# Experts' tokens packed in 35 tiles of 128 rows, weights in a ring addressed by a register, sums in two tables, and a new sort of the edges

## The chip, the cores and the metric

The kernel runs on one core of one Trainium2 chip. The metric is the device time of one execution in microseconds (us). A core has five engines that run their own instruction streams and meet at semaphores: PE (matrix products and transposes), DVE (elementwise work and reductions), ACT (activations and scaled copies), POOL (which also issues the indirect transfers, gathers and adds by a list of row numbers) and SP (which issues most of the other transfers). Each engine takes its instructions in the order in which they stand. All transfers share 16 DMA engines.

## The reference, cut to what matters

A graph layer over 1250 nodes and 21250 edges is followed by a layer of 16 experts.

```python
x = x + gnn(layernorm(x), src, dst, ...)      # per edge: gather xs[dst], weigh, segment_sum by src
y = layernorm(x)                               # 1250 rows of 512
gates = softmax(y @ w_gating)                  # 16 experts, the two best of each row are kept
# each expert takes at most 312 tokens, in order of the rows, first choices first
expert_inputs = einsum('bnd,bnec->ebcd', y, dispatch)
hidden = relu(einsum('ebcd,edh->ebch', expert_inputs, w1))      # 512 -> 256
expert_outputs = einsum('ebch,ehd->ebcd', hidden, w2)           # 256 -> 512
x = x + einsum('ebcd,bnec->bnd', expert_outputs, combine)       # two scaled rows a token at most
```

All of it is in float32.

## The kernel before

The program is written out by hand: the instructions of each engine stand in a list, and waits on semaphores (`wait_ge`) order them against the others. `wait_if` leaves out a wait that is always fulfilled.

**The sort** (`tile_step` on DVE, `lane_distance` and `lane_step` on ACT, `invert` on PE). The edges are ordered by the bucket of their source node into tiles of 128 slots. For each of 170 columns of 125 edges, a one-hot row of the lane (`lane_oh`, 128 wide) and a one-hot row of the tile (`tile_oh`, 188 wide, holding the edge's number) are made, and PE multiplies them, so that the edge's number lands at (lane, tile). Five columns make a step, 34 in all. In the first 8 (`FULL`) DVE makes both one-hots; after that ACT makes three lanes of five by two activations (distance, then 1 minus it, cut at zero), and DVE two lanes and five tiles. At the end DVE adds two halves of the number (L955) and writes the list `idx_all` (L956). Meanwhile the layer norm's rows are projected (`project`) and stored as the node table.

**The message loop** (`gather_rec`, `gather_xg`, `messages` and others) takes half a tile-group of 4 tiles at a time: POOL gathers the edges' records, then the nodes' rows by the records; PE, ACT and DVE make messages and sum them into `agg`.

**The node products and the gating.** Sums are multiplied by the layer's weights, x is updated and stored in the table `sum_tab`, the second layer norm's rows are stored as `y_tab`; logits, maxima and counts give each token its place, and by a product of one-hots the lists `eidx` (which row to gather for a place), `sidx` (where to add it) and `egate` (by what to scale it).

**The experts.** Each of 16 experts has three tiles of 104 places, filled or not. POOL's `gather_tokens(e)` fetches three tiles of rows of `y_tab`; PE's `tokens_T(e)` transposes them (12 transposes, L1420), DVE copies them to SBUF, PE multiplies them by the first weights (L1433), ACT cuts at zero (L821), PE multiplies by the second weights (L1448), ACT (L828) and DVE scale, and POOL's `add_rows(e)` adds the rows to `sum_tab` with three indirect transfers (L613), after the adds of the expert before have landed, since a row can occur twice. SP loads the weights of expert e + 2 when expert e is done. At the end one transfer copies `sum_tab` to the output (L469). A product in float32 shows as two records in the trace, a transpose as one.

## Time and profile before

| what | value |
| --- | --- |
| device time, median of 3 (lowest to highest) | 932.67 us (932.11 to 934.51) |
| the profiled execution: its own time, its span | 937.53 us, 935.8 us |
| busy: PE, DVE, POOL, ACT | 84%, 75%, 56%, 45% of the span |
| sort, until the list is used by the first gather | 0 to 121 us |
| message loop, first product to last sum | 142 to 642 us |
| node products and gating, until the first token gather | 642 to 734 us |
| experts, until the copy to the output is issued | 734 to 925.5 us |
| copy to the output | 925.5 to 935.8 us |

The span runs from the first to the last instruction of the profiled execution. The rows below count in us from its start. A row of the order of time gives start, duration, engine, line, operation and tiles, and in brackets how long the engine stood idle before it and what ended that. A landing time of a transfer runs from the start of its issue to its arrival.

### The profile page before, as it was taken

The page shows a single profiled execution, that of the slowest core. Times are in us where ns is not written, and L with a number is a line of the kernel's source. Part 1 is how long each engine was busy: PE and PEld are TensorE (multiplying, and loading weights), DVE is VectorE, ACT ScalarE, POOL GpSimd, SP SyncE. Part 2 cuts the span into 40 slices and gives each one's busy share as a digit, 9 for nine tenths or more (in the row PEclk, how much of TensorE's full clock was granted, in tenths as well). Part 3 has the DMA queues.
Part 4 walks back from the last instruction along what each step waited for, and adds up shares of the span by engine and source line. Part 5 has one row for each costly group of instructions (what it writes and reads, how often), then busy time and mean ns, then how long its engine had stood idle before and what let it go on. Part 6 is the DMA issues. An engine that isn't in the chain of part 4 may idle for free.

```text
span 935.8 us, 15439 instructions
## 1 busy us (share of the span) xinstructions
PE 782.0 (84%) x3857; PEld 411.0 (44%) x3857; DVE 699.6 (75%) x2063; ACT 417.6 (45%) x1070; POOL 528.0 (56%) x538
## 2 busy tenths in 40 slices
PE   0485519999999999999999999998955599998992
PEld 0462214444444444444444444445744455555650
DVE  9989927999999999999999999996745212121210
ACT  0358715555655555655656655554352021211120
POOL 4620047777777777777777777730000357767762
PEclk9989968999999999999999999999977599999997
DMA  9129713333333334333333333350222269888886
GB/s 216 36 77 252 227 51 97 97 98 111 111 111 97 96 99 113 110 105 97 96 107 105 115 100 96 97 103 12 66 79 66 66 155 222 224 215 198 206 177 152
DMA packets 55626, 113.71 MB, mean 122 GB/s; under 512 B 11646, under 2 KB 24146, under 8 KB 55261
## 3 DMA queue, kind: packets, MB, share of 16 engines
q0 software_dynamic: 31472, 72.02, 30.9%
q1 hardware_dynamic: 23567, 41.09, 15.1%
q8 instruction: 17, 0.28, 0.1%
q10 hardware_dynamic: 552, 0.17, 0.1%
q14 instruction: 18, 0.15, 0.1%
HBM read 87.36 MB, written 23.82 MB: 119 GB/s over the span
## 4 chain that ended last, share of the span: by engine, by line
DVE 44%; issue 18%; PE 14%; DMA 11%; POOL 7%; DVEq 4%; ACT 1%; POOLq 0%; SPq 0%; ACTq 0%
DMA sum_tab<-shared,sidx 8%; DVE work L980 6%; DVE shared L988 5%; DVE work L992 5%; DVE work L986 5%; POOL sum_tab L613 5%; DVE region L1013 5%; DVE shared L942 3%; DVE shared L983 2%; PE ps L1275 2%; PE ps L1289 2%; DVE shared L999 2%; DVE shared L940 2%; DVE onehot L1022 1%; DMA shared<-y_tab,eidx 1%
## 5 line engine op out<-in xcount | busy, mean ns | idle before, releaser
L564 POOL DMA_INDIRECT shared<-node_tab,work x185 | 177.6, 960 | 61.2 <-issue 54.6
L1289 PE MATMUL ps<-shared,onehot 128*64 128x256 f32 x1480 | 200.6, 391 | 12.3 <-ACT shared L735 9.6
L1275 PE MATMUL ps<-wf,work 128*128 128x512 f32 x370 | 204.7, 635 | 6.2 <-DVE work L966 5.5
L735 ACT ACTIVATE shared<-shared,work 128x128 f32<-128x128 f32 x555 | 176.7, 390 | 69.9 <-DVE shared L983 69.9
L554 POOL DMA_INDIRECT work<-edge_tab,idx x144 | 146.8, 1020 | 55.3 <-issue 30.8
L1289 PEld LDWEIGHTS ps<-shared,onehot 128*64 128x64 f32 x1480 | 93.9, 136 | 155.6 <-issue 127.8
L1013 DVE TENSOR_TENSOR region<-region,ps 128x512 f32 x185 | 128.6, 695 | 0.4 <-DVE region L1013 0.4
L600 POOL DMA_INDIRECT shared<-y_tab,eidx x48 | 48.2, 1004 | 131.3 <-DVE eidx L1152 113.2
L988 DVE TENSOR_TENSOR shared<-ps,shared 128x384 f32<-128x384 f32 x185 | 105.0, 567 | 0.0
L613 POOL DMA_INDIRECT sum_tab<-shared,sidx x48 | 77.4, 1613 | 44.2 <-DMA sum_tab<-shared,sidx 23.4
L554 POOL DMA_INDIRECT work<-edge_tab,idx_all x41 | 42.7, 1041 | 80.8 <-DVE idx_all L956 68.6
L1448 PE MATMUL ps<-we,region 128*104 128x512 f32 x192 | 85.7, 596 | 0.5 <-ACT region L821 0.5
L983 DVE TENSOR_TENSOR shared<-ps,shared 128x256 f32<-128x256 f32 x185 | 80.1, 433 | 6.7 <-PE ps L1277 6.6
L715 ACT COPY work<-ps 128x128 f32<-128x128 f32 x47 | 12.5, 265 | 159.5 <-PE ps L1259 159.5
L1163 DVE COPY region<-ps 128x416 f32<-128x416 f32 x48 | 25.8, 585 | 72.9 <-PE ps L1420 72.6
L1275 PEld LDWEIGHTS ps<-wf,work 128*128 128x128 f32 x370 | 56.2, 191 | 47.5 <-issue 38.7
L1433 PE MATMUL ps<-region,we 128*128 128x312 f32 x256 | 72.2, 437 | 0.8 <-DVE region L1163 0.8
L1022 DVE TENSOR_SCALAR onehot<-iota_f,work 128x64 f32<-128x64 f32 x185 | 66.2, 359 | 6.4 <-DMA work<-edge_tab,idx_all 6.4
L1277 PE MATMUL ps<-bf_split,ones 128*128 128x512 bf16 x185 | 70.7, 382 | 0.0
L980 DVE TENSOR_SCALAR work<-shared,work 128x128 f32<-128x128 f32 x185 | 65.4, 353 | 4.2 <-DMA shared<-node_tab,work 4.2
L1172 DVE TENSOR_SCALAR shared<-ps,egate 104x512 f32<-104x512 f32 x16 | 12.0, 751 | 74.3 <-PE ps L1448 74.3
L992 DVE SCALAR_TENSOR_TENSOR work<-shared,work 128x128 f32<-128x128 f32 x185 | 66.6, 360 | 0.0
(230 smaller groups left out, 1143.6 us busy)
## 6 DMA issues: line engine op xcount, KB each, us to landing
we<-in_L_ffn_w_dram SPq DMA_DIRECT2D x32, 512.0 KB, 5.6
region<-zero SPq DMA_DIRECT2D x1, 5120.0 KB, 32.0
shared<-node_tab,work POOLq DMA_INDIRECT x185
out_dram<-sum_tab SPq DMA_DIRECT2D x1, 2500.0 KB, 9.9
edge_tab<-shared SPq DMA_DIRECT2D x1, 2380.0 KB
work<-edge_tab,idx POOLq DMA_INDIRECT x144, 2.4
x<-in_x_dram SPq DMA_DIRECT2D x1, 2240.0 KB
node_tab<-tab_sb SPq DMA_DIRECT2D x10, 224.0 KB
```

The lines of the kernel that those rows point to most:

```text
L554: nc.gpsimd.indirect_dma_start(rec[:, m4, t, :], None, edge_tab, bass.IndirectOffsetOnAxis(ap=which[:, t:t + 1], axis=0)).then_inc(s_recin ...
L564: nc.gpsimd.indirect_dma_start(xg[:, slot, :, :].rearrange("p a c -> p (a c)"), None, node_tab, bass.IndirectOffsetOnAxis(ap=rec_u[:, m4, ...
L613: nc.gpsimd.indirect_dma_start(sum_tab, bass.IndirectOffsetOnAxis(ap=sidx[:, SJ * e + j:SJ * e + j + 1], axis=0), yo[:, b, j, :], None, co ...
L735: ins = nc.scalar.activation(msg[:, t, 5 + i, :], msg[:, t, 8, :], ACT.Copy, scale=rec[:, m4, t, R_U + i:R_U + i + 1])
L980: v.tensor_scalar(dot[:, 0, :], xs[:, 1, :], u[:, R_U:R_U + 1], None, ALU.mult).then_inc(s_dot, 1)
L983: v.tensor_tensor(m[:, 0:9:8, :], W[:, 0:2, :], xs[:, 0:1, :].broadcast_to([128, 2, C]), ALU.mult).then_inc(s_sc, 1)
L988: v.tensor_tensor(m[:, 1:4, :], W[:, 3:4, :].broadcast_to([128, 3, C]), xs[:, 1:4, :], ALU.mult)
L992: link3 = v.scalar_tensor_tensor(dot[:, 2, :], xs[:, 3, :], u[:, R_U + 2:R_U + 3], dot[:, 1, :], ALU.mult, ALU.add)
L1013: v.tensor_tensor(to, to, ps[:, 2 + t, :], ALU.add).then_inc(s_acc, 1)
L1275: mm(ps[:, t % 2, :], h[:, b, 128 * t:128 * t + 128], wf2[:].rearrange("p g c -> p (g c)"), start=True, stop=False)
L1289: ins = mm(ps[COLS * half:COLS * half + COLS, 2 + t, 256 * part:256 * part + 256], lanes, msg[:, t, 4 * half + 2 * part:4 * half + 2 * par ...
L1448: ins = mm(ps[0:SP, 5 + j, :], hT[:, a, SP * j:SP * j + SP], we2[:, b, a, :], start=a == 0, stop=a == 1)
```

## The change

The kernel has about 120 more lines. Most buffers become pieces of one tensor `big`, so that space is shared between stages.

- **Experts.** The places of all experts are packed one after the other; each expert's share is rounded up to tiles of 128, so that 35 tiles (`ETILES`) hold every case. A table `at_expert` says where in `big` the weights of a tile's expert lie; PE loads it into a register for each tile (`hidden_of`) and reads the weights at that address. For tile p, in the texts below, T is `tokens_T(p)` (four transposes), H is `hidden_of(p)` (four products of 256 columns, now tokens by weights), R is `hidden_T(p)` (two transposes of the cut result), O is `outs(p)` (two products of 512 columns). ACT cuts (`relu`) and scales (`scale`), DVE copies (`copy_xd`, `copy_hT`).
- **Weights.** A ring of 14 places; the weights of experts 3 and 4 are loaded in the sort, 0 to 2 in the message loop, 5 to 9 after the rows of `y_tab`, 10 to 13 when the lists are ready, 14 and 15 when places come free.
- **Sums.** Even tiles add to one table (which holds x), odd tiles to another (which starts at zero). An add waits for the add two tiles before it, in the same table. At the end both tables are read back (`load_back`), summed on DVE in five pieces and stored.
- **Sort.** ACT makes all five lanes of the later 26 steps, each by one Sign activation; the sign's steps are turned into one-hots at the end by one more product on PE (`step_diff`). The counting rows come from POOL as float32, without DVE's conversion (L849). The edges' unit vectors are made on DVE between the 8 first and the 26 later steps instead of on POOL; ACT takes copies of weights from POOL. At the loop's start the second batch of records is gathered ahead of the first batch of nodes.
- **Gating.** A scan over the experts' tile counts gives the first place of each expert; place and tile are taken out of the number by bit operations.

```diff
-KS_ACT = 3
+KS_ACT = 5
...
+TB = 128
+EMOST = -(-CAP // TB)
+ETILES = (2 * N + NE * (TB - 1)) // TB
+ESLOT = 4 * HID + 2 * D
+ESLOTS = 14
+EBASE = 3584 - ESLOT
...
+        def load_back(eng, b):
+            eng.wait_ge(s_added[b], 16 * ((ETILES + 1 - b) // 2))
+            eng.wait_ge(s_eo, ETILES)
+            for n in range(NC // 2):
+                for rows in (slice(0, SPLIT), slice(SPLIT, P)):
+                    eng.dma_start(back[rows, b, 2 * n:2 * n + 2, :],
+                                  add_tab[b][2 * P * n:2 * P * n + 2 * P, :].rearrange(
+                                      "(c p) d -> p c d", p=P)[rows]).then_inc(s_back[n], 16)
...
+            def load_expert(e):
+                at = EBASE + ESLOT * ((e + 1) % ESLOTS)
+                sp.dma_start(part_of_big(at, 4 * HID).rearrange("p (a h) -> p a h", a=4),
+                             we1_in[e:e + 1, :, :].rearrange("o (a p) h -> p (o a) h", p=128)).then_inc(s_we[e], 16)
...
+            sp.wait_ge(s_acc, HALF * PEEL)
+            for e in range(3):
+                load_expert(e)
...
+                sp.dma_start(add_tab[1][0:N, :].rearrange("(c p) d -> p c d", p=P)[rows],
+                             zero[rows].unsqueeze(1).broadcast_to([rows.stop - rows.start, NC, D])).then_inc(s_sums, 16)
...
+            for e in range(5, 10):
+                load_expert(e)
+            sp.wait_ge(s_at, 1)
+            sp.wait_ge(s_eidx, 1)
+            for e in range(10, 14):
+                load_expert(e)
+            for e in (14, 15):
+                sp.wait_ge(s_eo, EMOST * (e - ESLOTS + 1))
+                load_expert(e)
+            load_back(sp, 0)
+            for n in range(NC // 2):
+                sp.wait_ge(s_total, n + 1)
+                for rows in (slice(0, SPLIT), slice(SPLIT, P)):
+                    sp.dma_start(out[2 * P * n:2 * P * n + 2 * P, :].rearrange("(c p) d -> p c d", p=P)[rows],
+                                 back[rows, 0, 2 * n:2 * n + 2, :]).then_inc(s_outst, 16)
+            sp.wait_ge(s_outst, 16 * NC)
...
             gather_rec(0, 0, 0, 0)
+            gather_rec(1, 1, 0, 0)
             for b in range(2):
                 pool.wait_ge(s_tabst[b], 32 * (NC // 2))
             gather_xg(0, 0, 0, 0)
-            gather_rec(1, 1, 0, 0)
...
+            def gather_tokens(p):
+                wait_if(pool, s_xdT, p - 2)
+                nc.gpsimd.indirect_dma_start(
+                    xd[:, p % 3, :], None, y_tab,
+                    bass.IndirectOffsetOnAxis(ap=eidx[:, p:p + 1], axis=0)).then_inc(s_xdin[p % 3], 16)
+            def add_rows(p, b):
+                pool.wait_ge(s_yo, p + 1)
+                wait_if(pool, s_added[b], 16 * (p // 2))
+                nc.gpsimd.indirect_dma_start(
+                    add_tab[b], bass.IndirectOffsetOnAxis(ap=sidx[:, p:p + 1], axis=0),
+                    yo[:, b, :], None, compute_op=ALU.add).then_inc(s_added[b], 16)
...
+            for p in range(ETILES):
+                add_rows(p, p % 2)
+                if p + 3 < ETILES:
+                    gather_tokens(p + 3)
...
+                nc.scalar.copy(wf2[:, part, :], wf2_raw[:, first + odd:first + 2 * C:2])
...
+            def lane_step(j, b):
...
+                for k in range(KS):
+                    ins = nc.scalar.activation(lane_oh[:, b, k, :], iota_f[0:P, 0:128], ACT.Sign,
+                                               bias=lane_half[:, bass.ds(KS * (FULL + j) + k, 1)])
+                ins.then_inc(s_laneoh, 1)
+            with act.Fori(0, (STEPS - FULL) // 2) as i:
+                for b in range(2):
+                    lane_step(2 * i + b, b)
+            act.wait_ge(s_invmm, STEPS)
+            nc.scalar.copy(idx_f[:], ps[:, 1, 0:2 * WIDE]).then_inc(s_steps, 1)
...
+            def relu(p, b):
+                act.wait_ge(s_hid, p + 1)
+                wait_if(act, s_hT, p - 1)
+                nc.scalar.activation(hs[:, b, :], ps[:, 2 + b, 0:HID], ACT.Relu).then_inc(s_hs, 1)
+            def scale(p, b):
+                act.wait_ge(s_eo, p + 1)
+                wait_if(act, s_added[b], 16 * (p // 2))
+                nc.scalar.activation(yo[:, b, :], ps[:, 5 + b, :], ACT.Copy, scale=egate[:, p:p + 1]).then_inc(s_yo, 1)
+            relu(0, 0)
+            act.wait_ge(s_egate, 1)
+            for p in range(ETILES):
+                if p + 1 < ETILES:
+                    relu(p + 1, (p + 1) % 2)
+                scale(p, p % 2)
+            load_back(act, 1)
...
-            link(v.tensor_copy(iota_f[:], iota_i[:]))
...
+            link(v.reciprocal(nrm[:, 2, :], nrm[:, 1, :]))
...
+            v.tensor_tensor(rec_all[:, :, R_U:R_U + 3], ev, nrm[:, 2, :].unsqueeze(2).broadcast_to([P, EC, 3]),
+                            ALU.mult).then_inc(s_recv, 1)
...
+            dve.wait_ge(s_slots, 1)
+            parts = ps[:, 3, 0:2 * WIDE].rearrange("p (t w) -> p w t", w=2)
+            link(v.tensor_copy(idx_f[:, 0:WIDE], parts[:, 1, :]))
+            v.scalar_tensor_tensor(idx_all[:, 0:WIDE], parts[:, 0, :], float(EC), idx_f[:, 0:WIDE],
+                                   ALU.mult, ALU.add).then_inc(s_idx, 1)
...
+            link(v.tensor_scalar(tiles_i[:, 0, :], tiles_f[:, 0, :], float(CAP), float(TB - 1), ALU.min, ALU.add))
+            link(v.tensor_scalar(tiles_i[:, 1, :], tiles_i[:, 0, :], 7, None, ALU.arith_shift_right))
+            link(v.tensor_scalar(tiles_f[:, 1, :], tiles_i[:, 1, :], 1.0, float(TB), ALU.max, ALU.mult))
...
+            link(v.tensor_scalar(place_i[:, 1, :, :], place_i[:, 0, :, :], 127, None, ALU.bitwise_and))
+            link(v.tensor_scalar(place_i[:, 2, :, :], place_i[:, 0, :, :], 7, None, ALU.arith_shift_right))
...
+            def copy_xd(p):
+                dve.wait_ge(s_xdT, p + 1)
+                wait_if(dve, s_hid, p - 1)
+                v.tensor_copy(xdT[:, p % 2, :], ps[:, p % 2, :]).then_inc(s_xdTsb, 1)
+            def copy_hT(p):
+                dve.wait_ge(s_hT, p + 1)
+                wait_if(dve, s_eo, p - 1)
+                b = p % 2
+                v.tensor_copy(hT[:, b, :, :].rearrange("p a n -> p (a n)"), ps[:, 4, HID * b:HID * b + HID]).then_inc(s_hTsb, 1)
...
+                to = back[:, 0, 2 * n:2 * n + 2, :]
+                dve.wait_ge(s_back[n], 64)
+                v.tensor_tensor(to, to, back[:, 1, 2 * n:2 * n + 2, :], ALU.add).then_inc(s_total, 1)
...
+            pe.wait_ge(s_steps, 1)
+            mm(ps[:, 3, 0:2 * WIDE], step_diff[:], idx_f[:], start=False, stop=True).then_inc(s_slots, 1)
...
+            def tokens_T(p):
+                pe.wait_ge(s_xdin[p % 3], 16 * (p // 3 + 1))
+                wait_if(pe, s_xdTsb, p - 1)
+                for m in range(4):
+                    ins = nc.tensor.transpose(ps[:, p % 2, C * m:C * m + C], xd[:, p % 3, C * m:C * m + C], ident[:])
+                ins.then_inc(s_xdT, 1)
+            def hidden_of(p):
+                if p < NE:
+                    pe.wait_ge(s_we[p], 32)
+                pe.wait_ge(s_xdTsb, p + 1)
+                wait_if(pe, s_hs, p - 1)
+                at = nc.values_load_multi_w_load_instructions(
+                    at_expert[0:1, p:p + 1], engines=[mybir.EngineType.PE], min_val=EBASE,
+                    max_val=EBASE + ESLOT * (ESLOTS - 1), skip_runtime_bounds_check_because=EWITHIN)[1][0]
+                for m in range(4):
+                    ins = mm(ps[:, 2 + p % 2, 0:HID], xdT[:, p % 2, C * m:C * m + C], big[:, bass.ds(at + HID * m, HID)],
+                             start=m == 0, stop=m == 3)
+                ins.then_inc(s_hid, 1)
+                return at
+            def hidden_T(p):
+                pe.wait_ge(s_hs, p + 1)
+                wait_if(pe, s_hTsb, p - 1)
+                for a in range(2):
+                    ins = nc.tensor.transpose(ps[:, 4, HID * (p % 2) + 128 * a:HID * (p % 2) + 128 * a + 128],
+                                              hs[:, p % 2, 128 * a:128 * a + 128], ident[:])
+                ins.then_inc(s_hT, 1)
+            def outs(p, at):
+                pe.wait_ge(s_hTsb, p + 1)
+                wait_if(pe, s_yo, p - 1)
+                for a in range(2):
+                    ins = mm(ps[:, 5 + p % 2, :], hT[:, p % 2, a, :], big[:, bass.ds(at + (4 * HID + D * a), D)],
+                             start=a == 0, stop=a == 1)
+                ins.then_inc(s_eo, 1)
...
+            tokens_T(0)
+            pe.wait_ge(s_at, 1)
+            at = hidden_of(0)
+            tokens_T(1)
+            hidden_T(0)
+            pe.wait_ge(s_egate, 1)
+            for p in range(ETILES):
+                at_next = hidden_of(p + 1) if p + 1 < ETILES else None
+                if p + 2 < ETILES:
+                    tokens_T(p + 2)
+                outs(p, at)
+                if p + 1 < ETILES:
+                    hidden_T(p + 1)
+                at = at_next
```

**The order on POOL in the expert stage**, where it begins: gathers of tokens and adds, before the change.

```order
L600 DMA shared<-y_tab,eidx 104x512 [waits s_yst0,s_yst1,s_eidx,s_xgin0]
L600 DMA shared<-y_tab,eidx 104x512 x5
L600 DMA shared<-y_tab,eidx 104x512 [waits s_xdT,s_sums,s_sidx]
L600 DMA shared<-y_tab,eidx 104x512 x2
L613 DMA sum_tab<-shared,sidx 1562x512 [waits s_yoa] x2
L613 DMA sum_tab<-shared,sidx 1562x512 [waits s_yov]
L600 DMA shared<-y_tab,eidx 104x512 [waits s_xdT]
L600 DMA shared<-y_tab,eidx 104x512 x2
L613 DMA sum_tab<-shared,sidx 1562x512 [waits s_yoa,s_added0]
L613 DMA sum_tab<-shared,sidx 1562x512 [waits s_yoa]
```

And with the change:

```order
L662 DMA big<-y_tab,eidx 128x512 [waits s_yst0,s_yst1,s_eidx,s_xgin0]
L662 DMA big<-y_tab,eidx 128x512 x2
L670 DMA add_tab<-big,sidx 1378x512 [waits s_yo,s_sums,s_sidx]
L662 DMA big<-y_tab,eidx 128x512 [waits s_xdT]
L670 DMA add_tab<-big,sidx 1378x512 [waits s_yo]
L662 DMA big<-y_tab,eidx 128x512 [waits s_xdT]
L670 DMA add_tab<-big,sidx 1378x512 [waits s_added0,s_yo]
L662 DMA big<-y_tab,eidx 128x512 [waits s_xdT]
```

Before, three gathers stand between three adds and the next three, and two experts' gathers ahead of the first add beside a third; now three gathers stand ahead, and then an add and a gather take turns.

**The order on PE in the expert stage**, in the middle: before, the second expert's first products (L1433), the transposes of the next tokens (L1420), and the second products (L1448).

```order
L1433 MATMUL ps<-region,we 128x312 [waits s_hT]
L1433 MATMUL ps<-region,we 128x312 x3
L1420 MATMUL ps<-ident,shared 128x104 [waits s_xdTsb,s_xdin0]
L1420 MATMUL ps<-ident,shared 128x104 x3
L1420 MATMUL ps<-ident,shared 128x104 [waits s_xdTsb]
L1420 MATMUL ps<-ident,shared 128x104 x3
L1420 MATMUL ps<-ident,shared 128x104 [waits s_xdTsb]
L1420 MATMUL ps<-ident,shared 128x104 x3
L1448 MATMUL ps<-we,region 104x512 [waits s_yoa,s_hT]
L1448 MATMUL ps<-we,region 104x512
L1448 MATMUL ps<-we,region 104x512 [waits s_yoa]
```

With the change, from the end of H of one tile: T of the next tile, O of the tile before (L1553), R (L1544), and the register load of the next H.

```order
L1534 MATMUL ps<-big 128x256
L1521 MATMUL ps<-ident,big 128x128 [waits s_xdTsb,s_xdin0]
L1521 MATMUL ps<-ident,big 128x128 x3
L1553 ISA [waits s_hTsb]
L1553 MATMUL ps<-big 128x512
L1553 ISA
L1553 MATMUL ps<-big 128x512
L1544 MATMUL ps<-ident,big 128x128 [waits s_hTsb,s_hs]
L1544 MATMUL ps<-ident,big 128x128
L1530 TENSOR_LOAD at_expert [waits s_hs,s_xdTsb,s_we3]
```

T of tile p + 2 still stands ahead of O of tile p, and the unit is a tile now, where it was an expert with three tiles.

**The order on ACT in the later steps of the sort**: before, one activation over three lanes (L705) and three distances (L695) a step.

```order
L705 ACTIVATE shared<-shared 125x384 [waits s_invmm]
L695 ISA [waits s_laneoh]
L695 ACTIVATE shared<-iota_f,lane_neg 125x128
L695 ISA
L695 ACTIVATE shared<-iota_f,lane_neg 125x128
L695 ISA
L695 ACTIVATE shared<-iota_f,lane_neg 125x128
L702 REGISTER_ALU
L704 REGISTER_ALU [waits s_labs]
```

With the change, five activations (L768) a step, each with its bias from a column given by a register:

```order
L768 ISA [waits s_invmm]
L768 ACTIVATE big<-iota_f,big 125x128
L768 ISA
L768 ACTIVATE big<-iota_f,big 125x128
L768 ISA
L768 ACTIVATE big<-iota_f,big 125x128
L768 ISA
L768 ACTIVATE big<-iota_f,big 125x128
L768 ISA
L768 ACTIVATE big<-iota_f,big 125x128
```

The wait for the distances is gone; the wait for PE to free the buffer remains.

## Rows read from the trace of the kernel before

**Rows 1.** Busy time of the engines in two stretches (us, PE, PEld, DVE, ACT, POOL).
```profile
core 0: us, PE busy (x) PEld busy (x) DVE busy (x) ACT busy (x) POOL busy (x), PEclk, DMA share, GB/s
190.00:300.00 110.00, 106.20 (x544) 47.48 (x544) 110.00 (x339) 64.18 (x176) 81.97 (x87) 1.00 0.38 106
...
760.00:800.00 40.00, 40.00 (x155) 23.13 (x154) 9.35 (x16) 8.51 (x15) 28.34 (x23) 1.00 0.88 220
```

**Rows 2.** Order of time, one expert's pass from 762 us on.
```profile
762.04 5.32 PE L1448 MATMUL ps<-we,region 128*104 128x512 f32 x12
...
763.97 0.69 ACT L828 ACTIVATE shared<-ps,egate 104x512 f32<-104x512 f32 x1 [2.36 <-PE ps L1448]
...
767.03 1.63 POOL L613 DMA_INDIRECT sum_tab<-shared,sidx  x1 [3.00 <-DMA sum_tab<-shared,sidx]
...
768.97 1.61 POOL L613 DMA_INDIRECT sum_tab<-shared,sidx  x1 [0.31 <-issue]
...
772.60 5.32 PE L1448 MATMUL ps<-we,region 128*104 128x512 f32 x12
```

**Rows 3.** Order of time, the first add of the stage.
```profile
753.60 0.69 ACT L828 ACTIVATE shared<-ps,egate 104x512 f32<-104x512 f32 x1 [2.42 <-PE ps L1448]
...
754.60 1.66 POOL L613 DMA_INDIRECT sum_tab<-shared,sidx  x1 [5.64 <-ACT shared L828]
```

**Rows 4.** Landing times of token gathers (y_tab), in 733-741, 890-896 and 750-765.
```profile
DMA to landing us min/median/max: 3.4/3.5/4.4
...
DMA to landing us min/median/max: 4.2/4.3/5.1
...
DMA to landing us min/median/max: 5.6/6.0/6.1
```

**Rows 5.** Landing times of the last four adds (sum_tab), in 912-922.
```profile
DMA to landing us min/median/max: 4.6/5.0/5.2
```

**Rows 6.** Order of time, the first token gather.
```profile
733.93 1.00 POOL L600 DMA_INDIRECT shared<-y_tab,eidx  x1 [113.18 <-DVE eidx L1152]
```

**Rows 7.** Busy time and PE's granted clock (third from the end) around a late gather.
```profile
855.00:858.00 3.00, 0.23 (x2) 0.14 (x2) 0.00 (x0) 0.43 (x1) 2.39 (x3) 0.95 1.02 301
858.00:860.00 2.00, 2.00 (x13) 2.00 (x13) 1.04 (x2) 0.00 (x0) 1.39 (x3) 0.50 1.11 230
860.00:862.00 2.00, 2.00 (x6) 0.92 (x5) 0.73 (x2) 0.00 (x0) 0.97 (x1) 0.72 0.97 244
```

**Rows 8.** Order of time, the transposes behind that gather.
```profile
857.86 2.34 PE L1420 MATMUL ps<-ident,shared 104*128 104x104 f32 x12 [2.77 <-DMA shared<-y_tab,eidx]
```

**Rows 9.** Order of time, one later step of the sort.
```profile
111.74 0.99 ACT L695 ACTIVATE shared<-iota_f,lane_neg 125x128 f32<-125x128 f32 x3
111.88 0.98 PE L1213 MATMUL ps<-shared 125*128 125x376 bf16 x5 [0.85 <-DVE shared L942]
...
113.16 1.29 DVE L942 TENSOR_SCALAR shared<-iota_f,tile_f,edge_w 125x188 f32<-125x188 f32 x4
...
113.72 0.98 PE L1213 MATMUL ps<-shared 125*128 125x376 bf16 x5 [0.86 <-DVE shared L942]
```

**Rows 10.** Order of time, the start of the message loop.
```profile
121.29 1.23 POOL L554 DMA_INDIRECT work<-edge_tab,idx_all  x1 [68.63 <-DVE idx_all L956]
122.82 0.95 POOL L554 DMA_INDIRECT work<-edge_tab,idx_all  x1 [0.30 <-issue]
...
130.63 0.94 POOL L564 DMA_INDIRECT shared<-node_tab,work  x1 [4.37 <-issue]
...
144.46 0.42 DVE L983 TENSOR_TENSOR shared<-ps,shared 128x256 f32<-128x256 f32 x1 [6.08 <-PE ps L1277]
```

**Rows 11.** Order of time, DVE before the sort.
```profile
2.03 5.72 DVE L849 CAST iota_f<-iota_i 128x256 f32<-128x256 int32 x1
...
30.15 1.21 DVE L902 RECIPROCAL shared<-shared 125x170 f32<-125x170 f32 x1
```

**Rows 12.** Transfers by line: the copy to the output (KB, us to landing).
```profile
out_dram<-sum_tab SPq DMA_DIRECT2D x1, 2500.0 KB, 9.9
```

More of the change, by code:

```diff
@@ L57 @@
 CAP = min(N, N * 4 // NE)
-SJ = 3
-SP = CAP // SJ
 HID = 256
+TB = 128
[4 more added lines that the diff above has]
+EBASE = 3584 - ESLOT
+EWITHIN = "a place in the ring of experts' weights, worked out from a count of at most 15"
 LN2 = float(np.log(2.0))
@@ L540, in _ @@
[L540 to L543 removed]
+            g_.tensor_copy(rec_all[:, :, R_W], ew)
+            g_.tensor_copy(rec_all[:, :, R_DST].bitcast(I32), dst_i).then_inc(s_recw, 1)
@@ L646, in _ @@
             nc.scalar.activation(nrm[:, 1, :], nrm[:, 0, :], ACT.Sqrt).then_inc(s_sqrt, 1)
+            act.wait_ge(s_win, 16 * 7)
+            for part, (first, odd) in enumerate(((0, 0), (2 * C, 0), (0, 1), (2 * C, 1))):
+                nc.scalar.copy(wf2[:, part, :], wf2_raw[:, first + odd:first + 2 * C:2])
+            both = 1.0 / np.sqrt(2.0 * C) / np.sqrt(float(C))
+            for kind, odd, scale in ((0, 0, Y0), (0, 1, Y1 / np.sqrt(3.0)), (1, 0, Y1), (1, 1, Y0)):
+                nc.scalar.mul(w1[:, kind, odd, :], w1_raw[:, kind, odd, :], float(scale * both))
+            nc.scalar.mul(w2[:], w2_raw, float(1.0 / np.sqrt(float(C))))
             act.wait_ge(s_stats, 1)
@@ L1210, in invert @@
                     pe.wait_ge(s_laneoh, s - FULL + 1)
+                bank = 1 if lanes_of_act else 3
                 for k in range(KS):
-                    first, last = isinstance(s, int) and s == k == 0, isinstance(s, int) and s == STEPS - 1 and k == KS - 1
-                    ins = mm(ps[:, 1, 0:2 * WIDE], lane_oh[:, b, k, :], tile_oh[:, b, k, :].bitcast(BF16),
-                             start=first, stop=last)
+                    ins = mm(ps[:, bank, 0:2 * WIDE], lane_oh[:, b, k, :], tile_oh[:, b, k, :].bitcast(BF16),
+                             start=isinstance(s, int) and s in (0, FULL) and k == 0,
+                             stop=isinstance(s, int) and s == STEPS - 1 and k == KS - 1)
                 ins.then_inc(s_invmm, 1)
@@ L1451, in _ @@
-            for e in range(NE):
-                expert(e, e % 2)
+            def tokens_T(p):
[17 more added lines that the diff above has]
+                return at
```

500 lines of the change are left out of this document (222 added, 278 removed).

## Prediction

> **What bounds the kernel now.** I read the stages first, by the busy time of each engine in a stretch [rows 1]: in the message loop DVE is busy 110.00 of 110 us, in the expert stage PE is busy 40.00 of 40. The change does not touch the message loop's body, so only the stages before and after it can move. One pass of an expert in order of time [rows 2] shows two chains of about equal length: the second products start at 762.04 and again at 772.60, 10.56 us apart, and PE has no pause in it; and POOL issues three adds 1.94 us apart and then waits 3.00 us for them to land before the next three. The landing times of the gathers [rows 4] and of the adds [rows 5] say what each indirect transfer takes when little else is moving.
>
> **The expert stage: who waits for whom.** PE's own work for one tile at full clock is 0.48 us for T (12 transposes of 104 columns took 2.34 at half clock [rows 7, 8], so four of 128 take 0.96 there and 0.48 at full), 1.77 for O (12 records in 5.32 [rows 2], four of them in one O), as much for H, which has as many columns, and 0.2 for R, together 4.2 us, 35 times: 147 us in place of 16 times 10.56. That would be a gain. But POOL's order decides it. `add_rows(p)` waits for the scaled rows of tile p, and `gather_tokens(p + 3)` is queued behind it; PE's T(p + 3) waits for that gather, and T(p + 3) stands ahead of O(p + 1) on PE. So one turn is: O(p), ACT's scale, POOL's add, POOL's gather, its landing, T(p + 3), O(p + 1). The same order of POOL stands in the kernel before, but there a gather has more than an expert's pass of 10.56 us to arrive; now it has one tile's 4.2.
>
> The turn, step by step: from the start of O to the start of the scaling 1.93 (762.04 to 763.97); scaling 0.69 [rows 2]; to POOL's issue 0.31 (753.60 + 0.69 to 754.60 [rows 3]); add and the gap behind it 1.94 (767.03 to 768.97 [rows 2]); gather to landing L; 0.13 until PE starts (an estimate: less than the 0.3 of POOL's gaps); T 0.48. That is 5.48 + L. The rows bound L: 3.4 for the first gathers with idle queues, 4.2 to 5.1 late in the stage, 5.6 to 6.1 at most, early in it [rows 4]. Here each gather comes 1.94 behind an add in the same queue, and an add needs 4.6 to 5.2 [rows 5]; if they share the engines in order the gather lands no earlier than 2.7 to 3.3 after its own start plus its own bytes. I take L = 3.8, near the low end, since nearly all weights are there by then. So 9.28 us at full clock.
>
> The Trainium skill puts a lower price on L: by "DMA: Bandwidth & Descriptors", Anatomy of one DMA, a transfer of this kind costs about 2.0 us and its bytes at 436 KB a us, an estimate of 2.6 for 256 KB. With it the turn would be 8.1 and the whole some 40 us shorter; the trace has no gather under 3.4, so the sum goes by the trace.
>
> PE then stands still for about 5.5 us of each turn. What such a gap does to its clock is seen once: PE waited 2.77 us for a gather until 857.86 [rows 8], the granted clock fell to 0.50 (1.2 GHz) for 858 to 860 and averaged 0.72 over 860 to 862 [rows 7], so about 3.3 us of work ran at half clock before it was back at 2.4 GHz. If each turn costs that once, T and the next 2.3 us, in O, run at half clock: 0.96 + 2.94 in place of 2.25, so 1.65 more. The bounds are 0 (the clock holds) and 2.25 (T and O wholly at half clock). I take 10.9 us for a turn. H(p + 2), R, the register load and DVE's copies lie beside the landing and cost nothing as long as they stay under some 6 us (H at half clock takes 3.5).
>
> The stage in sum: before, from the first gather at 733.93 [rows 6] to the end of the span at 935.8, 201.9 us. After: first gather to first scaling, 19.7 before (753.60 [rows 3]), 18 now since one gather and not three is waited for, though weight loads are under way; 32 turns of 10.9, 349; then H, two O and the copies between, 6; scaling, issue and landing of the last add, 6; and the end. There 5 MB are read back, summed and 2.5 MB stored, where one copy of 2.5 MB took 9.9 us [rows 12]: between two and three times that, 20 to 30, I take 25. Sum 404, so 202 us more.
>
> **The front.** DVE loses its conversion of 5.72 us at 2.03 and the reciprocal of 1.21 ahead of the sort [rows 11]; inputs and the nine copies that ACT takes over come in between, so 5 us less (bounds 0 and 7). In the sort's 26 later steps a step is 1.84 (111.88 to 113.72), DVE's five and two one-hots; five alone are 1.6 (four in 1.29), and ACT's five Signs 1.6 (three in 0.99) [rows 9]: 6 us less, nothing if ACT's five are slower than that, 10 if DVE alone counts. The six operations on the unit vectors now stand on DVE in the middle of the sort: 3 us more (1.2 for the reciprocal alone to 7.3 for six like it). ACT's copy, one more product on PE and DVE's second operation at the end: 1.5 more (0 to 3, by lengths as in [rows 9]). At the loop's start the first gather is issued at 121.29, the node rows at 130.63, the first product with them starts at 144.46 [rows 10], 23.2 later, held up by the second batch of records, which is issued last. Now eight record gathers come first (1.25 each with the gap, after the first: 121.29 to 122.82 for that one, then 0.95 and 0.3 [rows 10]), then four of nodes, the last landing some 3.6 behind its start [rows 4]: 18 us, 5 less. Together 11.5 less. In the gating stage some twelve more short DVE operations stand in the chain, 0.1 to 0.4 each (0.42 for 256 columns [rows 10]): 2.4 more. Loads of 3 MB moved into the message loop and the zeros for the second table lie beside DVE's 110 of 110 [rows 1] and cost nothing there; if they slowed the loop's gathers, DVE would wait for them, a few us for 3 MB at the 9.9 us of 2.5 MB [rows 12].
>
> **Sum.** 935.8 + 202 - 11.5 + 2.4 = 1128.7 for the span. The profiled execution took 937.53, 1.7 over its span, and the median of the runs is 4.9 below it: 1125 us.
>
> **Rivals.** *The clock holds*, the gaps being too short in most turns: 9.28 a turn, 52 us less, 1073. For it speaks that PE works 4.2 us in each turn; against it the fall after 2.77 us [rows 7, 8]. The Trainium skill ("TensorE: Matmul & The Clock Gate", HAM oscillation) says of a loop that waits for a transfer in each pass that the clock falls in each pass; by it all of T and O would be slow, 19 us more than my sum. *The gather really queues behind the add*: L of 6 as in [rows 4] behind other traffic, 13.1 a turn, 1195. Against it speaks that the queues are nearly empty. *PE stays the bound and the kernel gets faster*: if the gather of tile p + 3 were not held back by the add of tile p, a tile would take 4.2, the stage 18 + 32 x 4.2 + 37 = 189, the whole 910. The point where it decides is a turn of 4.9 us (201.9 + 9.1 = 18 + 32 P + 37); since 5.48 is spent without any landing at all, only another order on POOL could do it. *The waits for an earlier add of the same table* (two tiles back) take 5.2 + 0.69 + 0.31 for two tiles, 3.1 a tile, and are hidden in every case; they would give 910 as well.
>
> **How the numbers follow.** My forecast (turns of 10 to 12, 1095 to 1160) 0.58; the clock holds 0.22; the gather queues 0.15; faster 0.03; about the same 0.02. A measurement of this kernel tells some 0.3% from no change. The range takes the first rival nearly down to L = 3.4 with it (1060) and most of the second (1185). Faster 0.03, same 0.01, slower 0.96.
>
> **What would show it.** In the profile after: POOL's adds and gathers in turn, each gather right behind an add, about 10.9 us from one add to the next; PE's largest wait is T for the gather; PE busy well under half in the stage, the clock at 0.5 in part of it. The first record gather comes at about 114 instead of 121, the first message 18 us later, the first token gather at about 725. Wrong would be: a turn under 5, PE without waits, gathers issued ahead of the adds; a front that gained nothing; or an end that takes much longer than 25 us.

## The result, and the profile after

The changed kernel takes 1155.22 us (median of 4 runs, 1153.87 to 1158.06), the kernel before 932.39 beside it: ratio 1.2386, 95% interval 1.2347 to 1.2424. The profiled execution took 1154.0 us, its span 1152.2.

The waits of the changed kernel from 720 us to the end (microseconds in all, times, longest):

```profile
POOL add_tab L670 <- ACT big L892: 295.4, 35, 17.5
ACT big L892 <- PE ps L1553: 289.9, 35, 9.9
DVE big L1250 <- PE ps L1521: 259.2, 35, 8.3
PE ps L1521 <- DMA big<-y_tab,eidx: 170.6, 33, 7.8
```

POOL waits for the scaled rows, ACT for O, PE for the gathers: a ring, in which each engine waits for the next. One turn of it in order of time, from one scaling to the next (R, the cut, DVE and weight loads are left out):

```profile
861.25 0.69 ACT L892 ACTIVATE big<-ps,egate 128x512 f32<-128x512 f32 x1 [8.67 <-PE ps L1553]
861.27 1.89 PE L1534 MATMUL ps<-big 128*128 x8
862.22 1.59 POOL L670 DMA_INDIRECT add_tab<-big,sidx  x1 [8.13 <-ACT big L892]
864.11 0.99 POOL L662 DMA_INDIRECT big<-y_tab,eidx  x1 [0.30 <-issue]
868.64 1.11 PE L1521 MATMUL ps<-ident,big 128*128 128x128 f32 x4 [5.47 <-DMA big<-y_tab,eidx]
869.54 3.62 PE L1553 MATMUL ps<-big 128*128 x4
873.20 0.69 ACT L892 ACTIVATE big<-ps,egate 128x512 f32<-128x512 f32 x1 [9.62 <-PE ps L1553]
```

The gather stands right behind the add, and PE idles 5.47 us until it lands; then T takes 1.11 us and O 3.62. The window from 760 to 1100 us (PE, PEld, DVE, ACT, POOL busy, granted clock, DMA share, GB/s) gives 0.77 for the clock, which was 1.00 from 760 to 800 before [rows 1], with little moving:

```profile
760.00:1100.00 340.00, 188.36 (x530) 112.63 (x530) 33.06 (x59) 31.45 (x59) 76.58 (x60) 0.77 0.27 53
```

The landmarks, from the order of time: first record gather, first two operations on node rows, first transposes after the message loop, first token gather, first scaling, the last scaling of a full turn, the last one, the second read-back, the last sum.

```profile
111.50 1.20 POOL L617 DMA_INDIRECT big<-edge_tab,idx_all  x1 [85.53 <-DVE idx_all L1023]
129.25 0.29 DVE L1048 TENSOR_SCALAR big<-big 128x128 f32<-128x128 f32 x1 [5.20 <-DMA big<-node_tab,big]
129.45 0.42 DVE L1051 TENSOR_TENSOR big<-ps,big 128x256 f32<-128x256 f32 x1
...
630.31 1.97 PE L1432 MATMUL ps<-ident,big 128*128 128x128 f32 x16 [1.29 <-DVE big L1081]
...
726.67 0.94 POOL L662 DMA_INDIRECT big<-y_tab,eidx  x1 [118.19 <-DVE eidx L1240]
...
746.06 0.69 ACT L892 ACTIVATE big<-ps,egate 128x512 f32<-128x512 f32 x1 [1.71 <-PE ps L1553]
...
1113.38 0.69 ACT L892 ACTIVATE big<-ps,egate 128x512 f32<-128x512 f32 x1 [8.88 <-PE ps L1553]
1119.85 0.69 ACT L892 ACTIVATE big<-ps,egate 128x512 f32<-128x512 f32 x1 [2.11 <-PE ps L1553]
1125.23 5.59 SPq L438 DMA_DIRECT2D big<-add_tab  x10
1145.58 1.23 DVE L1271 TENSOR_TENSOR big<-big 125x1024 f32<-125x1024 f32 x1 [0.29 <-DMA big<-add_tab]
```

So 32 turns took 1113.38 - 746.06 = 367.3 us, 11.48 each (10.33 to 12.20). The front gained 9.8 us up to the first record gather (121.29 [rows 10]) and 15 up to the node rows' second operation (L1051, at 129.45; the same operation stood at 144.46 before [rows 10]).

### The profile page after: what moved, and what is told of

Same layout as the page of the kernel before. It is cut to its first block, busy times and chain, and to the rows that moved or that the text cites. A ratio compares the mean times of both kernels' runs of the same rounds, so it can differ in the third digit from the quotient of the medians.

```text
span 1152.2 us, 15813 instructions
## 1 busy us (share of the span) xinstructions
PE 828.6 (72%) x3804; PEld 444.4 (39%) x3850; DVE 691.2 (60%) x2032; ACT 423.7 (37%) x1116; POOL 485.0 (42%) x499
## 4 chain that ended last, share of the span: by engine, by line
issue 33%; DVE 29%; PE 16%; POOL 7%; DMA 6%; ACT 3%; DVEq 3%; SPq 2%; ACTq 0%; POOLq 0%
POOL add_tab L670 4%; DVE big L1056 4%; DVE big L1048 4%; DVE big L1081 4%; DVE big L1054 4%; DVE big L1060 4%; PE ps L1391 4%; PE ps L1377 3%; POOL big L662 2%; DMA big<-y_tab,eidx 2%; ACT big L768 2%; DVE big L1067 2%; DVE big L1051 2%; PE ps L1553 1%; DMA big<-add_tab 1%
## 5 line engine op out<-in xcount | busy, mean ns | idle before, releaser
L1391 PE MATMUL ps<-big,onehot 128*64 128x256 f32 x1480 | 200.5, 391 | 18.5 <-ACT big L802 8.8
L1377 PE MATMUL ps<-wf,big 128*128 128x512 f32 x370 | 205.3, 637 | 11.9 <-DVE big L1034 8.3
L802 ACT ACTIVATE big<-big 128x128 f32<-128x128 f32 x555 | 176.9, 390 | 78.1 <-DVE big L1051 78.1
L627 POOL DMA_INDIRECT big<-node_tab,big x185 | 178.0, 962 | 58.4 <-issue 50.0
L617 POOL DMA_INDIRECT big<-edge_tab,idx x144 | 147.2, 1022 | 55.1 <-issue 33.2
L1521 PE MATMUL ps<-ident,big 128*128 128x128 f32 x140 | 36.1, 407 | 170.6 <-DMA big<-y_tab,eidx 170.6
L1391 PEld LDWEIGHTS ps<-big,onehot 128*64 128x64 f32 x1480 | 93.8, 136 | 155.2 <-issue 131.2
L1081 DVE TENSOR_TENSOR big<-big,ps 128x512 f32 x185 | 124.8, 675 | 0.4 <-DVE big L1081 0.4
L1553 PE MATMUL ps<-big 128*128 x140 | 113.1, 957 | 0.6 <-DVE big L1257 0.6
L1056 DVE TENSOR_TENSOR big<-ps,big 128x384 f32<-128x384 f32 x185 | 100.8, 545 | 0.0
L1051 DVE TENSOR_TENSOR big<-ps,big 128x256 f32<-128x256 f32 x185 | 76.2, 412 | 0.0
L1534 PE MATMUL ps<-big 128*128 x280 | 73.9, 411 | 2.5 <-DVE big L1250 2.5
## 6 DMA issues: line engine op xcount, KB each, us to landing
big<-zero SPq DMA_DIRECT2D x1, 5120.0 KB, 31.8
```

Source lines behind the costliest of these rows:

```text
L617: nc.gpsimd.indirect_dma_start(rec[:, m4, t, :], None, edge_tab, bass.IndirectOffsetOnAxis(ap=which[:, t:t + 1], axis=0)).then_inc(s_recin ...
L627: nc.gpsimd.indirect_dma_start(xg[:, slot, :, :].rearrange("p a c -> p (a c)"), None, node_tab, bass.IndirectOffsetOnAxis(ap=rec_u[:, m4, ...
L802: ins = nc.scalar.activation(msg[:, t, 5 + i, :], msg[:, t, 8, :], ACT.Copy, scale=rec[:, m4, t, R_U + i:R_U + i + 1])
L1051: v.tensor_tensor(m[:, 0:9:8, :], W[:, 0:2, :], xs[:, 0:1, :].broadcast_to([128, 2, C]), ALU.mult).then_inc(s_sc, 1)
L1056: v.tensor_tensor(m[:, 1:4, :], W[:, 3:4, :].broadcast_to([128, 3, C]), xs[:, 1:4, :], ALU.mult)
L1081: v.tensor_tensor(to, to, ps[:, 2 + t, :], ALU.add).then_inc(s_acc, 1)
```

## The experiments

All times are medians beside the kernel before on the same chip. Theory: POOL's order (gather behind add) and PE's (T ahead of O) make the turn, and the slow clock is a part of it. The chief rivals: the transfers themselves bind, or the waits for an earlier add.

**Gathers first.**

```diff
-                add_rows(p, p % 2)
                 if p + 3 < ETILES:
                     gather_tokens(p + 3)
+                add_rows(p, p % 2)
```

> The changed kernel with POOL's two calls in its last loop exchanged: gather_tokens(p + 3) is issued before add_rows(p), everything else as it is. Theory (POOL's order makes the turn): a gather now leaves POOL one tile earlier, so the chain scale, add, gather, landing, T, O spreads over two tiles; its 9.3 to 10 us make 4.7 to 5 a tile, above PE's 4.2, in place of 11.48. 32 turns save about 207 us: 948 us (935 to 965), and PE's waits for the token gathers fall from 171 us to under 30. Rival (the transfers themselves are the bound: adds and gathers of one queue share it, and one pair takes 11 us however it is issued): no change, 1150 to 1155. Rival (the waits for the earlier add of the same table come into view): 6 to 7 us a tile, 985 to 1015, with ACT and POOL waiting for adds to land.

Measured: 947.79 us, ratio 1.0162 (1.0134 to 1.0189). Turns alternate between 4.1 and about 5.8 us, 5.05 in the mean; PE's wait for the gathers is 30.3 us in all, in place of 170.6:

```profile
PE ps L1521 <- DMA big<-y_tab,eidx: 30.3, 18, 8.1
```

```profile
760.00:900.00 140.00, 119.34 (x498) 77.53 (x497) 30.84 (x55) 29.31 (x55) 71.97 (x56) 0.99 0.61 116
```

Two lines exchanged take back 207 of the 223 us lost, with every byte still moved. Both rivals fall: the transfers moved 116 GB/s from 760 to 900 us, where the changed kernel moved 62, and the waits for an earlier add come to 0.6 us in all.

**TensorE kept busy in the wait.**

```diff
                 if p + 2 < ETILES:
+                    for k in range(5):
+                        mm(ps[:, 7, :], ident[:], onehot[:].rearrange("p a c -> p (a c)"), start=True, stop=True)
                     tokens_T(p + 2)
```

> The changed kernel with five extra products of 512 columns for each tile on TensorE, put between the first product of tile p + 1 and the transposes of tile p + 2, into a bank that nothing reads; POOL's order is unchanged. Theory (a part of the turn is the slow clock after the wait): five such products fill the 4.3 to 5.5 us of waiting nearly, the granted clock in the stage stays at 0.9 or more, T goes from 1.11 to under 0.6 and O from 3.2 to under 2.2; 11.48 a turn becomes 9.3 to 10, 48 to 70 us less, 1085 to 1107. Rival (the landing alone makes the turn, the clock only shortens what is hidden): within 5 us of 1155. Rival (the extra products come in the way): slower than 1160.

Measured: 1100.52 us (1.1796, 1.1762 to 1.183), 55 less. In order of time, gather, T, O and the next scaling:

```profile
858.15 0.99 POOL L662 DMA_INDIRECT big<-y_tab,eidx  x1 [0.31 <-issue]
862.57 0.66 PE L1521 MATMUL ps<-ident,big 128*128 128x128 f32 x4 [1.06 <-DMA big<-y_tab,eidx]
863.06 1.88 PE L1553 MATMUL ps<-big 128*128 x4
864.98 0.69 ACT L892 ACTIVATE big<-ps,egate 128x512 f32<-128x512 f32 x1 [7.35 <-PE ps L1553]
```

The granted clock is 1.00 from 760 to 1050:

```profile
760.00:1050.00 290.00, 258.04 (x840) 139.52 (x839) 33.49 (x60) 32.13 (x60) 76.95 (x61) 1.00 0.32 62
```

From T's start to the scaling it is 2.41 us (862.57 to 864.98), 4.23 in the mean of the changed kernel: the slow clock costs 1.82 us a turn. From gather to T it stays at 4.41 in the mean (4.36 in the changed kernel), and a turn takes 9.71. The landing is the larger part, the clock the smaller one.

**T behind O on PE.**

```diff
+                outs(p, at)
                 if p + 2 < ETILES:
                     tokens_T(p + 2)
-                outs(p, at)
```

> The changed kernel with the transposes of tile p + 2 written behind the second products of tile p on PE, POOL's order unchanged. Theory (the turn is one because T(p + 3) stands ahead of O(p + 1)): now O(p + 1) doesn't wait for the gather that the add of tile p holds back, only the first products of tile p + 3 do, so the chain closes over two tiles with the copy and the first product in it: 9.3 to 10 and 1 and 1.8 make 12 to 13, 6 to 6.5 a tile: 160 to 175 us less, 980 to 995. Rival (the order on PE is without weight, the gather is late for whatever comes next): 1150 to 1155. Rival (transfers are the bound): no change either.

Measured: 1040.4 us (1.114, 1.1115 to 1.1166). The direction is the theory's, the size is not: 7.96 a tile. Turns are now short and long by pairs, and two make 15.9 us in the mean (15.0 to 16.6). The chain of one pair, of 16.5:

```profile
858.16 0.69 ACT L892 ACTIVATE big<-ps,egate 128x512 f32<-128x512 f32 x1 [2.02 <-PE ps L1553]
861.02 0.99 POOL L662 DMA_INDIRECT big<-y_tab,eidx  x1 [0.30 <-issue]
865.36 0.66 PE L1521 MATMUL ps<-ident,big 128*128 128x128 f32 x4 [1.86 <-DMA big<-y_tab,eidx]
866.05 0.69 DVE L1250 COPY big<-ps 128x512 f32<-128x512 f32 x1 [6.42 <-PE ps L1521]
867.89 3.78 PE L1534 MATMUL ps<-big 128*128 x8 [1.67 <-issue]
871.46 3.17 PE L1553 MATMUL ps<-big 128*128 x4
874.67 0.69 ACT L892 ACTIVATE big<-ps,egate 128x512 f32<-128x512 f32 x1 [2.58 <-PE ps L1553]
```

The expectation had H and O at full clock (1.99 and 1.88 in the pass before this one); here they take 3.78 and 3.17, 3.1 us more, and 1.2 pass between the copy's end and H. In the other long turns H takes 3.5 to 3.8 us, O 1.9 to 3.2.

**Both orders.** The two edits above together.

> Both edits: gather_tokens(p + 3) before add_rows(p) on POOL, transposes of tile p + 2 behind the second products of tile p on PE. Theory: the chain of 12 to 13 us now closes over three tiles, 4.0 to 4.3 a tile, and PE's own 4.2 us are the bound; the clock stays at 2.4 GHz for most of the stage. Against the 11.48 that is 7 us a tile, 225 us less: 930 us (920 to 945), which is about the time of the kernel before. Rival (waits for the earlier add, some 6 a tile): 980 to 1000. Rival (transfers are the bound): 1150.

Measured: 960.43 us (1.029, 1.0261 to 1.0318), 13 more than gathers first alone; the expectation failed. The gathers are early now (7.7 us from gather to T), but every turn takes 5.37 to 5.46 us:

```profile
831.98 0.60 PE L1521 MATMUL ps<-ident,big 128*128 128x128 f32 x4
832.61 0.69 DVE L1250 COPY big<-ps 128x512 f32<-128x512 f32 x1 [4.35 <-PE ps L1521]
833.80 1.99 PE L1534 MATMUL ps<-big 128*128 x8 [1.00 <-DVE big L1250]
```

H of the next tile comes right behind its transposes, so PE waits 1.00 us a tile for their copy, which O had covered.

**Gathers two ahead.** Four gathers ahead of the loop, then:

```diff
+                if p + 4 < ETILES:
+                    gather_tokens(p + 4)
                 add_rows(p, p % 2)
-                if p + 3 < ETILES:
-                    gather_tokens(p + 3)
```

> The order on POOL of the first experiment, and the gathers one more tile ahead: four are issued at first, then gather_tokens(p + 4) before add_rows(p); still three buffers, PE's order as changed. Theory (the chain of 9.87 us over two tiles, 4.94 a tile, was the rest): over three tiles it makes 3.3, under PE's 4.10 a tile, which now bounds every turn: 32 times 0.85 to 0.95 us less than the 947.8 us of the first experiment, 917 to 922, 1.2 to 1.7% under the kernel before. Rival (adds and gathers together fill the transfers: the landing rises from 4.8 us as they come closer): 935 to 948. Rival (the waits for the add two tiles back, landed some 8.3 us after its scaling began): about 4.2 a tile, 925.

Measured: 923.24 us, ratio 0.9911 (0.9894 to 0.9928): 0.9% faster than the kernel before, and 1 us above the expected range, since a tile takes 0.78 us less than with gathers first, not 0.85 to 0.95. PE is the bound, as in the third rival of the prediction, at 4.27 us a tile (ACT waits twice for an earlier add, 4.8 us in all):

```profile
760.00:860.00 100.00, 99.91 (x421) 66.67 (x420) 26.09 (x48) 24.90 (x47) 60.18 (x47) 1.00 0.71 138
```

**One table out.** The end of the kernel before, on the first table alone: the kernel leaves out the sums of the odd tiles.

> The same as gathers two ahead, and at the end only the first table is copied out by one transfer, as in the kernel before: the sums in the second table, half of the experts' outputs, are left out, and so are both read-backs, the additions on DVE and the stores. Theory (the second table costs its end: 27 us from the last add's landing to the end of the span, where one copy of 2.5 MB takes 9.9 and some 2 around it): 13 to 16 us less than gathers two ahead, 902 to 908. Rival (the end's time is the wait for the last add and the copies, however many tables): within 4 us of it.

Measured: 908.03 us (0.9746, 0.9726 to 0.9766), 15.2 less than gathers two ahead: that is the price of the second table at the end (reading both back, the sums on DVE and the stores, in place of one copy).

**Adds of 16 rows.**

```diff
-                    add_tab[b], bass.IndirectOffsetOnAxis(ap=sidx[:, p:p + 1], axis=0),
-                    yo[:, b, :], None, compute_op=ALU.add)
+                    add_tab[b], bass.IndirectOffsetOnAxis(ap=sidx[0:16, p:p + 1], axis=0),
+                    yo[0:16, b, :], None, compute_op=ALU.add)
```

> The changed kernel, POOL's order unchanged, with each add cut to 16 of its 128 rows (the sums of the other rows are left out). Theory (the gather's landing of 4.35 us instead of the 3.9 in the prediction comes from the add's bytes ahead of it in the queue): gather to T falls to 3.4 to 3.8 us, the add itself takes POOL 1.2 to 1.6 us; 0.6 to 1.2 a turn, 19 to 38 us less than 1155: 1117 to 1136. Rival (the landing is the gather's own): gather to T stays within 0.15 us of 4.35 and only POOL's time for the add shrinks: 1143 to 1155.

Measured: 1108.7 us (1.1894, 1.1864 to 1.1923), 8 us below the range. From gather to T it is 3.59 in place of 4.36, the add with its gap 1.62 in place of 1.89, and T to scaling 4.09 in place of 4.23; the turn is 10.28, which makes 38 us. The rest lies outside the turns: the first scaling comes 2.6 us sooner, and the last one stands 3.8 us nearer to the end of the span. So 0.8 us of the landing came from the 112 rows of the add that are left out; whether by their bytes or by their number, this run doesn't tell. The 3.59 that stay still have 16 rows ahead of them.

**The loop's start in the kernel before.**

```diff
             gather_rec(0, 0, 0, 0)
+            gather_rec(1, 1, 0, 0)
...
             gather_xg(0, 0, 0, 0)
-            gather_rec(1, 1, 0, 0)
```

> The kernel before with one edit: the second batch of record gathers is issued ahead of the wait for the node table and of the first node gathers, as the changed kernel has it. Theory (this order is the cause of the 5.2 us that the changed kernel's loop starts sooner after its first gather): the first product with node rows starts 5 us earlier, at 139.4, and the loop's pace is DVE's, so 4 to 5 us remain: ratio 0.995. Rival (POOL's queue of gathers sets the loop's first steps, and a sooner start is given back there): ratio within 0.002 of 1. Rival (the node gathers of the first batch come later, so the start is later): slower by 2 to 5 us.

Measured: 926.78 us, ratio 0.995 (0.9928 to 0.9971). The operation L983 on node rows, which stood at 144.46 [rows 10], starts 5.24 us sooner, and the gain is kept to the loop's end, where PE's transposes start at 637.04 (second row; third row, the transposes of the kernel before):

```profile
139.22 0.41 DVE L983 TENSOR_TENSOR shared<-ps,shared 128x256 f32<-128x256 f32 x1
...
637.04 1.97 PE L1330 MATMUL ps<-ident,region 128*128 128x128 f32 x16 [1.26 <-DVE region L1013]
```

```profile
642.58 3.63 PE L1330 MATMUL ps<-ident,region 128*128 128x128 f32 x16 [1.27 <-DVE region L1013]
```

**Four edits of what was left**, each on gathers two ahead. *Weights spread*: a wait on `s_acc` of `HALF * PEEL + 40 * e` ahead of each of three loads.

> Gathers two ahead, and the loads of experts 0 to 2 in the message loop are no longer issued together after 24 tiles of messages but after 24, 64 and 104 of them. Theory (in the changed kernel 3 MB leave SyncE at 198.45 to 200.9 and DVE waits 2.41 us at 206.44 for a gather of node rows that lands late: they are the cause): one load of 1 MB at a time delays the gathers by a third, less than their lead; the wait of 2.41 us goes, 923.2 becomes 920.8, ratio to gathers two ahead 0.997. Rival (the lead of the gathers is too short at that place anyhow): the wait stays, no change. Rival (each of three loads makes a wait of its own): 0 to 3 us slower.

*Gating kept warm*: the products of the second experiment, seven and eight of them, at the two places.

> Gathers two ahead, and extra products of 512 columns on TensorE into a bank that nothing reads: seven ahead of the 40 products of line 1510, eight ahead of the transposes of the first tile. Theory (the gating stage's products run at half clock after a wait of 8.5 us, and the first tile's after one of 7.8): the 40 products go from 8.8 us to 4.4, the first H from 3.8 to under 2: 5 to 7 us less, 916 to 918. Rival (the 40 products are bound by loading their stationary operand of 128 columns, which a faster clock doesn't shorten): 8.8 stays, 1 to 3 us less from the first tile alone. Rival (the extra products end later than what PE waits for): up to 3 us slower.

*End in 4 KB*: `"(p r) d -> p r d"` in place of `"(c p) d -> p c d"`.

> Gathers two ahead, and at the end the two tables are read back, and the sums stored, with ten successive rows of a table on a partition and two of them, 4 KB, at a time, in place of rows of 2 KB 125 apart. Theory (the end is bound by transfers, whose engines are busy all the time from 895 to 915 at 250 to 340 GB/s in rows of 2 KB, while one copy in pieces of 10 KB moved 2.5 MB in 9.9 us): 27 us become 20 to 23, 916 to 919. Rival (bytes bind, whatever the pieces): within 1.5 us of 923.

> The three edits together on the gathers two ahead. Theory: they lie in different stages and add up: 923.2 less 2.4, 5 to 7 and 4 to 7, 907 to 912, ratio to the kernel before 0.973 to 0.979. Rival (one of them fails as its rivals say): 912 to 920.

Measured: 922.25 (0.9874, 0.9851 to 0.9897), 922.97 (0.9878, 0.9854 to 0.9902), 924.37 (0.9893, 0.9869 to 0.9918) and 922.36 us (0.988, 0.9853 to 0.9907). The kernel before took 933.47 beside them and 932.11 beside gathers two ahead (923.24, ratio 0.9911), so a gain of some 3 us is neither shown nor excluded for any of them. The 916 to 919 us expected of the second and the third edit and the 907 to 912 of all together did not come; the 2.4 us of the first would lie within that uncertainty. The traces tell more.

The wait in the message loop stands in the changed kernel (first row) and with the loads spread (second row):

```profile
206.44 0.46 DVE L1048 TENSOR_SCALAR big<-big 128x128 f32<-128x128 f32 x1 [2.41 <-DMA big<-node_tab,big]
```

```profile
207.72 0.34 DVE L1048 TENSOR_SCALAR big<-big 128x128 f32<-128x128 f32 x1 [2.54 <-DMA big<-node_tab,big]
```

One load of 1 MB, issued at 199.6, is enough for the whole wait; the later two, at 309.8 and 417.5, make none, and the kernel before with its records first, which has no loads there, has none. It is a matter of the moment, as far as the order of time shows: the first load is issued in the middle of four gathers of node rows (196.6 to 200.3), the later two behind the last gather of four (307.9 and 415.8) and ahead of the next four (315.0 and 422.5). In the changed kernel the four gathers from 195.4 to 199.2 land after 3.2 to 7.3 us. No run placed the first load between two such groups.

With all edits together the 40 products of line 1510 (1512 there) run at full clock, twice 2.45 us (third and fourth row) in place of the 8.81 of the changed kernel (first row), so their weights' loading was not the bound. The kernel before had 6.30 (second row), at a granted clock of 0.59. With the warm edit alone the same seven extra products take 6.82 us, with all edits 8.23; so there PE waits 1.88 us behind them and 0.76 between the halves, and the second half runs at 0.50 (last row). From the counts (L1502) to the first token gather it is 3.1 us less with all edits (17.5 for 20.6):

```profile
716.65 8.81 PE L1510 MATMUL ps<-big 125*128 125x70 f32 x40 [8.54 <-DVEq L1225]
```

```profile
726.30 6.30 PE L1408 MATMUL ps<-region 125*104 125x96 f32 x40 [6.61 <-DVEq L1148]
```

```profile
717.82 2.45 PE L1512 MATMUL ps<-big 125*128 125x70 f32 x20 [0.48 <-DVEq L1225]
721.02 2.45 PE L1512 MATMUL ps<-big 125*128 125x70 f32 x20 [0.75 <-DVEq L1225]
```

```profile
721.60 4.54 PE L1512 MATMUL ps<-big 125*128 125x70 f32 x20 [0.76 <-DVEq L1225]
```

In single traces the stages ahead differ by nearly as much: L1502 starts between 704.98 and 707.78 us in the five kernels with gathers two ahead. In 4 KB the end lasts as long: from the last add to the end of the span 31.9 us, 31.8 without. Why rows of twice the length gain nothing wasn't tried further.

## Why the prediction was right

1125 was forecast, 1155 came, inside the range and on the forecast's own branch, near its upper end (1160). The mechanism was the one named, shown from three sides: POOL's order alone undone (207 us back), PE's order alone undone (115), the clock alone (55). One sign failed: PE was to be busy well under half in the stage, and its records fill 188 of 340 us, 55%, since T and O take longer at the slow clock. The point at which the rival "PE stays the bound" was to decide, a turn of 4.9 us, held too: at 5.05 the kernel was slower than before, at 4.27 faster, and it took another order on POOL, as the prediction had said.

The 30 us that were missing are sizes of terms.

- **The turn**, 11.48 for 10.9, 18 us in all. Scaling to add 1.00 and add to gather 1.89 were right (1.00 and 1.94), T to scaling at full clock exactly so (2.41). The landing with PE's start was 4.36 for 3.93: it was taken near the low end of its bounds because the weights would be there by then, but the add just ahead is in the queue, 0.8 us of it. The middle of the rows was nearer: the 48 token gathers of the kernel before landed after 4.4 us in the median, the changed kernel's from 745 us on after 4.3. (The prediction's "no gather under 3.4" holds for token gathers; record gathers, with shorter rows, landed after 2.4 in the median.) The slow clock cost 1.82 for 1.65; T was slow in 27 of 32 turns, and O took 2.83 to 3.62 us in all of them (1.88 at full clock). By the Trainium skill's HAM oscillation ("TensorE: Matmul & The Clock Gate") the clock falls in each pass; the trace agrees, though 1.82 lies below the 2.25 of T and O slow throughout. The Trainium skill's "DMA: Bandwidth & Descriptors" (Anatomy of one DMA) gave an estimate of 2.6 for the landing; even behind adds of 16 rows it measured 3.5 in the median.
- **Start, tail and end of the stage**: first gather to first scaling 19.4 (18), tail 6.5 (6), last add 5.4 (6), end 27.0 (25, bounds 20 to 30): 3.3 us.
- **The gating stage**: 6.1 us more than before, from L1474 to the first token gather, for 2.4. The DVE chain was 1.9. What was left out is the 40 products, 8.81 for 6.30, at a granted clock of 0.50 behind an 8.54 us wait, and 1.8 ahead of the counts: ACT waits 2.71 us (first row) for a store of `y_tab` to land, 0.65 before (second row), and one of the gate's products behind it takes 1.85 in place of 1.03. Why the store lands later wasn't tried.

```profile
683.52 0.81 ACT L864 ACTIVATE xn<-x,shift,rstd 125x512 f32<-125x512 f32 x1 [2.71 <-DMA y_tab<-xn]
```

```profile
694.82 0.81 ACT L797 ACTIVATE xn<-x,shift,rstd 125x512 f32<-125x512 f32 x1 [0.65 <-DMA y_tab<-xn]
```

- **The message loop** lost 2.7: the loads were priced at nothing, with "a few us" as the bound if they slowed gathers. That bound was the truth: 2.41 us are the one wait for a gather beside the first loads. The zeros for the second table are issued only behind the loop, at 630.29.
- **The front** gained 15.0 for 11.5. The order of the gathers gave 5.2 (5), shown by itself. The rest gave 9.8 for 6.5, since a late step of the sort takes 1.46 us, not the 1.6 of ACT's five Signs, close to the bound "DVE alone counts" (10 us).
- **From span to median**: 3.0 over, where the profiled execution before had stood above its median; 6.7 us, no cause but the choice of execution.

Together 18.4 + 3.3 + 3.7 + 2.7 - 3.5 + 6.7, and 1.1 less in the node stage between loop and gating (48.8 for 49.9, not forecast): 30.2 us, as measured.

## What to carry to other kernels

On an engine that issues in order, ask of each prefetch what is queued ahead of it: a gather behind a write that waits for the computation is no prefetch, though three buffers stood ready here. Count the ring from engine to engine and divide by the tiles that it spans; one call moved up by a line made a turn of 11.48 us one of 5.05, and one tile more made it 4.27. Then price the idle time a second time, at the clock that follows it.

## What the runs showed that was not expected

Early in the changed kernel two of POOL's selections last as long as the DVE operation beside them, and end with it within 0.2 us, while their like a little later takes 0.29:

```profile
5.93 3.58 POOL L566 TENSOR_SCALAR_AFFINE_SELECT ident<-ident 128x128 f32<-128x128 f32 x1 [0.16 <-POOL ones L564]
9.46 7.26 POOL L569 TENSOR_SCALAR_AFFINE_SELECT tri<-tri 125x125 f32<-125x125 f32 x1
19.52 0.29 POOL L580 TENSOR_SCALAR_AFFINE_SELECT step_diff<-step_diff 128x128 f32<-128x128 f32 x1
```

```profile
5.66 3.70 DVE L941 TENSOR_TENSOR big<-big,iota_f 125x3400 f32<-125x3400 f32 x1
9.39 7.24 DVE L945 TENSOR_TENSOR_SCAN big<-big 125x3400 f32<-125x3400 f32 x1
```

In the kernel before, ahead of these two operations of DVE, the same two selections took 0.29 us each. POOL's next operation starts at 16.67, and from there on it has no pause over 0.2 us until PE's first products, which wait for a later selection (L584), start at 20.74; so POOL itself was late, and not only its records. What held it, and what a shorter stay would bring, wasn't tried.

At the end of the span the transfer engines are busy without a break at 289 GB/s in pieces of 2 KB; in pieces of 4 KB (893 to 917 us there) they are as busy, at 263:

```profile
1126.00:1150.00 24.00, 0.00 (x0) 0.00 (x0) 6.13 (x5) 0.00 (x0) 0.00 (x0) 0.50 1.03 289
```
